# Spreading routing weights in TensorE's row halves, and doubling the detail maps in PSUM

### What is the reference?

```python
# experts of layers 1 to 3: w_dense holds the two chosen weights of each pixel, 0 elsewhere
for e in range(8):
    h = gelu(xf @ W1[e] + b1[e])
    out = out + w_dense[:, e:e + 1] * (h @ W2[e] + b2[e])

# mixer of layer 2: p, q, r, s are the four pixels of each 2x2 block
cH = (p + q - r - s) * 0.5
cV = (p - q + r - s) * 0.5
cD = (p - q - r + s) * 0.5
up = lambda t: jax.image.resize(t, (B, C, H, W), method='bilinear')
enhanced = jnp.concatenate([x, up(cH), up(cV), up(cD)], axis=1)
y = jnp.einsum('bchw,oc->bohw', enhanced, conv_w)
mean = jnp.mean(y, axis=(0, 2, 3)); var = jnp.mean((y - mean) ** 2, axis=(0, 2, 3))
out = relu((y - mean) * rsqrt(var + 1e-5) * gamma + beta)
```

### Which lines change?

The routing parts are written a second time into columns 64 to 111 of each tile of `parts`, so that the transposes give 112 rows: the 48 rows once in the lower and once in the upper half of the partitions. `select` holds the even experts in its lower and the odd ones in its upper half. The products of experts 0 to 5 are issued in pairs, one in each row half, and each pair waits for the terms of the pair before; experts 6 and 7 are issued alone.

In layer 2's mixer the normalized tile is laid out by even and odd image rows. The detail map is made transposed, with pixels of both chunks in the 128 partitions, copied to SBUF, and multiplied by a constant 64x256 doubling matrix (`up`); this product is added in PSUM to the product with w0. The VectorE steps of the doubling go, and statistics and ReLU read PSUM. Twelve idle products ahead of the statistics product become six.

```diff
-        select = sb("select", [48, EXPERTS * 128], BF16)
+        select = sb("select", [112, EXPERTS // 2 * 128], BF16)
         toeplitz = sb("toeplitz", [128, 2 * 2 * PIX])
...
+        bn_relu = mixer[2]
...
-        parts = sb("parts", [128, TILES * 48], BF16)
-        rows = sb("rows", [48, COLS], BF16)
+        parts = sb("parts", [128, TILES * 112], BF16)
+        rows = sb("rows", [112, COLS], BF16)
...
-        zpad = sb("zpad", [128, 16 * 10])
-        hpad = sb("hpad", [128, 2 * 10 * 16])
+        z_rows = sb("z_rows", [128, 128])
...
-                def wide_at(e):
-
-                    at = max(TRANSPOSE_AT + (fc > 1) + 1 + e // 2, fc * (e - 1) + 1)
-                    return at - 1 if fc == 1 and e == NE - 2 else at
-
-                def wide(e):
-
-                    if e == 0:
+                def pair_at(p):
+
+                    return max(TRANSPOSE_AT + (fc > 1) + 1 + p, 2 * fc * p + (fc > 1))
+
+                def spread(e):
+
+                    at, r = e // 2 * 128, slice(64 * (e % 2), 64 * (e % 2) + 48)
+                    mm(bank[6 + e % 2][:, :], select[r, at:at + 128], rows[r, :], start=True, stop=True)\
+                        .then_inc(S["moe_wide"], 1)
+
+                def wide_pair(p):
+
+                    if p == 0:
                         pe.wait_ge(S["route_rows"], l)
-                    if e >= 2:
-                        pe.wait_ge(S["moe_term"], (NE - 1) * (l - 1) + e - 1)
-                    mm(bank[6 + e % 2][:, :], select[0:48, e * 128:(e + 1) * 128], rows[0:48, :],
-                       start=True, stop=True).then_inc(S["moe_wide"], 1)
+                    else:
+                        pe.wait_ge(S["moe_term"], (NE - 1) * (l - 1) + 2 * p)
+                    spread(2 * p)
+                    spread(2 * p + 1)
+
+                def wide_late(e):
+
+                    pe.wait_ge(S["moe_term"], (NE - 1) * (l - 1) + e - 1)
+                    spread(e)
 
                 def wides(u, after_down):
 
-                    for e in range(NE if l else 0):
-                        if wide_at(e) == u and (fc > 1 or e >= NE - 2) == after_down:
-                            wide(e)
+                    if l == 0:
+                        return
+                    for p in range(NE // 2 - 1):
+                        if pair_at(p) == u and (fc > 1) == after_down:
+                            wide_pair(p)
+                    for e in (NE - 2, NE - 1):
+                        if (fc * (e - 1) + 1 if fc > 1 else NE - 2 + (e == NE - 1)) == u and after_down:
+                            wide_late(e)
...
-                            last = tr(bank[7][0:48, :].bitcast(BF16)[:, i * 128:(i + 1) * 128],
-                                      parts[:, i * 48:(i + 1) * 48], ident16[:, :])
+                            last = tr(bank[7][0:112, :].bitcast(BF16)[:, i * 128:(i + 1) * 128],
+                                      parts[:, i * 112:(i + 1) * 112], ident16[:, :])
...
-            norm(5, x[4], x_ready(4))
+            for j in range(INNER):
+                pe.wait_ge(S["x_ready"], x_count(4, j))
+                mm(bank[4 + j][:, 0:PIX].rearrange("p (a y w) -> p a y w", a=2, w=SIDE), P("first", "center"),
+                   chunk(x[4], j).rearrange("p (y a w) -> p a y w", a=2, w=SIDE), start=True, stop=True)\
+                    .then_inc(S["ln_centered"], 1)
+            averages(5)
             pe.wait_ge(S["l2_loaded"], 16)
             pe.wait_ge(S["corner_w"], 7)
-            for j in range(INNER):
-                pe.wait_ge(S["ln_out"], 2 * 5 + j + 1)
-                corners = chunk(normed[5], j).rearrange("p (y a x b) -> p a b y x", a=2, b=2, x=SIDE // 2)
-                for c in range(4):
-                    last = mm(bank[1 + j][:, 0:64].rearrange("p (y x) -> p y x", x=SIDE // 2),
-                              corner_w[:, c * 128:(c + 1) * 128], corners[:, c // 2, c % 2],
-                              start=c == 0, stop=c == 3)
-                last.then_inc(S["z_ps"], 1)
-            mm(bank[0][:, :], P("l2", "w0"), normed[5][:, :], start=True, stop=True).then_inc(S["w0_ps"], 1)
-            busy(12, bank[3][:, :])
+            y_ps = (bank[0][:, 0:PIX], bank[2][:, 0:PIX])
+            corners = normed[5][:, :].rearrange("p (a n b) -> p a b n", a=2, b=2)
+            in_rows = normed[5][:, :].rearrange("p (a j y w) -> p j y a w", a=2, j=INNER, w=SIDE)
+            by_row = lambda out: out.rearrange("p (y a w) -> p y a w", a=2, w=SIDE)
+            pe.wait_ge(S["ln_out"], 2 * 5 + 1)
+            mm(by_row(y_ps[0]), P("l2", "w0"), in_rows[:, 0], start=True, stop=False)
+            pe.wait_ge(S["ln_out"], 2 * 5 + 2)
+            for c in range(4):
+                last = mm(bank[1][:, 0:128], corners[:, c // 2, c % 2], corner_w[:, c * 128:(c + 1) * 128],
+                          start=c == 0, stop=c == 3)
+            last.then_inc(S["z_ps"], 1)
+            mm(by_row(y_ps[1]), P("l2", "w0"), in_rows[:, 1], start=True, stop=False)
+            pe.wait_ge(S["z_rows"], 1)
+            for j in range(INNER):
+                r = slice(64 * j, 64 * j + 64)
+                mm(y_ps[j], z_rows[r, :], P("l2", "up")[r, :], start=False, stop=True).then_inc(S["y_ps"], 1)
+            busy(6, bank[3][:, :])
             pe.wait_ge(S["bn_stats"], 1)
             mm(bank[4][:, 0:2], P("l2", "pair_mean"), bn[:, 6:8], start=True, stop=True).then_inc(S["bn_ps"], 1)
             busy(11, bank[3][:, :])
...
-            act(chunk(bn_relu, 1), chunk(bn_in, 1), ACT.Relu, bias=bn[:, 16:17], scale=bn[:, 14:15])\
+            act(chunk(bn_relu, 1), bank[2][:, 0:PIX], ACT.Relu, bias=bn[:, 16:17], scale=bn[:, 14:15])\
                 .then_inc(S["bn_out"], 1)
...
-                part = [parts[:, :].rearrange("p (g a e) -> p g a e", a=3, e=8)[:, :, n, :] for n in range(3)]
-                st.link(V.tensor_copy(part[0], g8(rt["weight"][:, :])))
-                st.link(TT(g8(rt["rem"][:, :]), g8(rt["weight"][:, :]), part[0], ALU.subtract))
-                st.link(V.tensor_copy(part[1], g8(rt["rem"][:, :])))
-                TT(part[2], g8(rt["rem"][:, :]), part[1], ALU.subtract).then_inc(S["route_parts"], 1)
+                by_tile = parts[:, :].rearrange("p (i w) -> p i w", i=TILES)
+                by_image = by_tile[:, :, 0:48].rearrange("p i (h a e) -> p i h a e", h=HALVES, a=3)
+                part = [by_image[:, :, :, n, :] for n in range(3)]
+                g28 = lambda name: rt[name][:, :].rearrange("p (i h e) -> p i h e", h=HALVES, e=8)
+                st.link(V.tensor_copy(part[0], g28("weight")))
+                st.link(TT(g28("rem"), g28("weight"), part[0], ALU.subtract))
+                st.link(V.tensor_copy(part[1], g28("rem")))
+                st.link(TT(part[2], g28("rem"), part[1], ALU.subtract))
+                V.tensor_copy(by_tile[:, :, 64:112], by_tile[:, :, 0:48]).then_inc(S["route_parts"], 1)
                 ve.wait_ge(S["route_transposed"], l)
-                V.tensor_copy(rows[:, :], bank[7][0:48, :].bitcast(BF16)[:, 0:COLS]).then_inc(S["route_rows"], 1)
+                V.tensor_copy(rows[:, :], bank[7][0:112, :].bitcast(BF16)[:, 0:COLS]).then_inc(S["route_rows"], 1)
...
+            parts_zero = st.mark(V.memset(parts[:, :], 0.0))
+            ve.wait_ge(st.sem, parts_zero)
...
-            norm(5)
-
-            zp = zpad[:, :].rearrange("p (b y x) -> p b y x", b=2, x=10)
-            hp = hpad[:, :].rearrange("p (b y x) -> p b y x", b=2, y=10)
-
-            def scaled(j):
-                ve.wait_ge(S["z_ps"], j + 1)
-                return st.mark(TS(zp[:, j, :, 1:9], bank[1 + j][:, 0:64].rearrange("p (y x) -> p y x", x=8), 1.0 / 32,
-                                  None, ALU.mult))
-
-            def side_edges(j, after):
-                ve.wait_ge(st.sem, after)
-                st.mark(V.tensor_copy(zp[:, j, :, 0:1], zp[:, j, :, 1:2]))
-                return st.mark(V.tensor_copy(zp[:, j, :, 9:10], zp[:, j, :, 8:9]))
-
-            def widened(j, after):
-                ve.wait_ge(st.sem, after)
-                st.mark(STT(hp[:, j, 1:9, 0::2], zp[:, j, :, 1:9], 3.0, zp[:, j, :, 0:8], ALU.mult, ALU.add))
-                return st.mark(STT(hp[:, j, 1:9, 1::2], zp[:, j, :, 1:9], 3.0, zp[:, j, :, 2:10], ALU.mult, ALU.add))
-
-            def top_edges(j, after):
-                ve.wait_ge(st.sem, after)
-                st.mark(V.tensor_copy(hp[:, j, 0, :], hp[:, j, 1, :]))
-                return st.mark(V.tensor_copy(hp[:, j, 9, :], hp[:, j, 8, :]))
-
-            def heightened(j, after):
-                ve.wait_ge(st.sem, after)
-                up = chunk(upsampled, j).rearrange("p (y t x) -> p y t x", t=2, x=SIDE)
-                st.mark(STT(up[:, :, 0, :], hp[:, j, 1:9, :], 3.0, hp[:, j, 0:8, :], ALU.mult, ALU.add))
-                return st.mark(STT(up[:, :, 1, :], hp[:, j, 1:9, :], 3.0, hp[:, j, 2:10, :], ALU.mult, ALU.add))
-
-            def with_w0(j, after):
-                ve.wait_ge(st.sem, after)
```

(70 more changed lines are left out.)

### What does the profiler show before the change?

The page is one execution under the profiler, slowest core; times in us unless marked ns, Lnnn a source line. Parts: engine busy times, 40 slices in busy tenths (PEclk is TensorE's granted clock), DMA queues, the critical chain, the costliest instruction groups (busy, mean ns, idle before and its releaser), DMA issues.

```text
span 206.4 us, 3091 instructions
## 1 busy us (share of the span) xinstructions
PE 195.5 (95%) x1120; PEld 91.2 (44%) x1120; DVE 126.8 (61%) x367; ACT 127.7 (62%) x213; POOL 42.5 (21%) x60
## 2 busy tenths in 40 slices
PE   7998999999999998999999999999999998699995
PEld 3654222348876764322222354533224496242222
DVE  0467879957641824954436348496475688677555
ACT  2626688646345683866667550498676684588763
POOL 7743000000000000102974000020750022020570
DMA  6999400000000000000000000000000000000001
GB/s 214 353 412 406 156 2 0 0 0 3 2 3 0 3 0 0 0 5 0 0 0 0 0 0 3 0 0 0 0 6 2 0 0 3 0 0 0 0 0 54
DMA packets 3119, 8.40 MB, mean 41 GB/s; under 512 B 550, under 2 KB 1072, under 8 KB 2976
## 3 DMA queue, kind: packets, MB, share of 16 engines
q1 hardware_dynamic: 2736, 7.60, 9.8%
q0 software_dynamic: 224, 0.46, 0.7%
q10 hardware_dynamic: 144, 0.13, 0.3%
HBM read 7.94 MB, written 0.26 MB: 40 GB/s over the span
## 4 chain that ended last, share of the span: by engine, by line
PE 79%; DVE 11%; ACT 7%; issue 2%; DVEq 0%; ACTq 0%
PE bank L367 18%; PE banks L384 9%; PE banks L295 8%; PE banks L385 7%; PE banks L560 6%; PE bank L306 4%; PE bank L300 4%; ACT hidden L732 3%; PE bank L348 3%; PE banks L521 2%; PE banks L502 2%; PE bank L617 2%; PE bank L485 2%; PE bank L329 2%; ACT rstd L694 1%
## 5 line engine op out<-in xcount | busy, mean ns | idle before, releaser
L732 ACT ACTIVATE hidden<-banks,pack_l 128x1024 f32<-128x1024 f32 (+1 forms) x43 | 44.9, 1053 | 19.5 <-PE banks L385 19.0
L367 PE MATMUL bank<-hidden,w 128*64 128x512 f32 (+1 forms) x160 | 41.4, 596 | 1.3 <-ACT hidden L732 1.3
L295 PE MATMUL banks<-idle_work 128*128 128x512 bf16 x123 | 31.7, 392 | 1.2 <-DVE idle_work L1015 1.2
L384 PE MATMUL banks<-split_x,w_hi 128*128 128x512 f16 x80 | 30.7, 384 | 0.0
L385 PE MATMUL banks<-split_x,w_lo 128*128 128x512 f16 x80 | 30.3, 379 | 0.0
L1457 POOL CAST split_x<-normed 64x256 f16<-64x256 f32 x8 | 3.9, 495 | 97.5 <-DVE normed L901 95.2
L384 PEld LDWEIGHTS banks<-split_x,w_hi 128*128 128x128 f16 x80 | 7.7, 97 | 27.2 <-issue 12.0
L690 ACT ACTIVATE squares<-bank 128x256 f32<-128x256 f32 x18 | 6.9, 383 | 20.8 <-PE bank L300 20.6
L295 PEld LDWEIGHTS banks<-idle_work 128*128 128x128 bf16 x123 | 12.2, 104 | 15.8 <-issue 4.4
L1466 POOL TENSOR_TENSOR total<-total,term 128x512 f32<-128x512 f32 x12 | 17.6, 1465 | 2.6 <-DVE term L992 2.0
L367 PEld LDWEIGHTS bank<-hidden,w 128*64 128x64 f32 x160 | 7.9, 134 | 18.7 <-issue 13.6
(11 more groups left out here) (316 smaller groups left out, 321.1 us busy)
## 6 DMA issues: line engine op xcount, KB each, us to landing
w_stage<-in_w SPq DMA_DIRECT2D x3, 512.0 KB, 13.8
w_stage<-in_w SPq DMA_DIRECT2D x1, 1024.0 KB, 11.1
conv<-in_conv SPq DMA_DIRECT2D x1, 800.0 KB, 8.2
w<-in_w SPq DMA_DIRECT2D x3, 256.0 KB, 14.0
w<-in_w SPq DMA_DIRECT2D x1, 512.0 KB, 11.1
toeplitz<-in_toeplitz SPq DMA_DIRECT2D x1, 512.0 KB, 11.7
gauss<-in_gauss SPq DMA_DIRECT2D x1, 512.0 KB, 12.9
pack_l<-in_pack_l SPq DMA_DIRECT2D x1, 373.5 KB, 14.9
```

The costliest lines, as they stand in the source:

```text
L295: mm(out, idle_work[:, 0:128], idle_work[:, 0:cols], start=True, stop=True)
L367: last = mm(out[64 * h:64 * h + 64, cut], w2[l][:, (f * NE + e) * CH:(f * NE + e + 1) * CH], hidden[v % 3][:, h * 512 + cut.start:h * 512 ...
L384: mm(out, w1_hi[l][:, at:at + 128], split_x[h][:, :], start=True, stop=False)
L732: last = act(hidden[u % 3][:, cut], both[u % 2][:, cut], ACT.Gelu, bias=P(f"l{l}", "e_b1")[:, e * fc + f:e * fc + f + 1])
```

### What were the times without the change?

| | us |
|---|---|
| time, median of 3 runs | 209.7 (209.54 to 209.79) |
| the profiled execution | 208.21 |
| its span in the trace | 206.4 |
| TensorE products, busy | 195.5 (95%) |
| TensorE weight loads, busy | 91.2 (44%) |
| VectorE busy | 126.8 (61%) |
| ScalarE busy | 127.7 (62%) |
| GpSimd busy | 42.5 (21%) |

### What happened to the run time?

Change in run time: -1.4%.

| | before | changed |
|---|---|---|
| time, median of 4 runs each | 209.75 us (209.54 to 210.10) | 206.90 us (206.68 to 207.23) |
| the profiled execution | 208.21 us | 206.68 us |
| its span | 206.4 us | 204.9 us |
| mean granted clock of TensorE | 1.000 | 0.992 |

The ratio is 0.9861, with a 95% interval of 0.9843 to 0.9879: 2.85 us less. The forecast was 206.6 us.

The account below looks back on a forecast made before the run. The prediction took TensorE to bound the kernel in the expert units and, alternating with VectorE, in layer 2's mixer. Routing 1.8 us plus mixer 1.5 made 3.3, cut to 3.1 for new hops: 206.6 us, range 205.5 to 208.1.

Parts of the forecast that it names:

- A pair costs 0.33 us instead of 0.54: Expert routing: two spreading products in different row halves overlap, so a pair costs about 0.33 us of the chain, not 0.54.
- 0.73, 0.53 and 0.53 us for the experts of layers 1, 2 and 3: Savings from paired spreading products: 0.73 us in layer 1, 0.63 each in layers 2 and 3, less perhaps 0.1.
- GpSimd's sum may keep 0.1 us: End of layers 2 and 3: GpSimd's running sum may keep 0.1 us of the 0.63 saved in each.
- The extra copy of the parts hides: Routing: the second copy of the parts hides before the transposes.
- 1.5 us from layer 2's mixer: Layer 2's mixer: statistics end near 127.0, six idle products hold TensorE until about 127.4, saving about 1.5 us; the rest stays.
- The fall of the clock as the way to slower: New layer-2 mixer chain: TensorE waits, its clock halves, two expert units take twice 2.1 us, about 210.8 us; slower 0.04.

Follow-up runs that it names:

- the one with the mixer alone: The kernel before with only the change's layer-2 mixer, routing parts, `select` and spreading products as before: 207.67 us, ratio 0.9907.

### Why was the prediction right, and where its terms were off?

The forecast was 3.1 us less, 206.6 us, and 206.9 was measured, 2.85 less. The mechanism was right. The main cause of the gain is TensorE's own path: layer 2's mixer got 1.86 us shorter, and the experts of layers 1 to 3, where pairs of spreading products now overlap, 1.62 us.

These figures come from traces cut at the first router product of each layer. Two traces show the whole: the kernel before, and the changed kernel with nine idle products more in gaps of layer 3's mixer, which kept the clock up there. Both reached layer 1's router at 83.00 us. The filled changed kernel:
```profile
83.00 1.06 PE bank L328 x8
...
132.39 1.06 PE bank L328 x8
...
179.41 1.07 PE bank L328 x8
```
The kernel before has these products at 83.00, 134.95 and 182.45. The spans are 206.4 and 202.9: 3.5 us. Such idle products in the kernel before left its three parts unchanged (router of layer 1 to that of layer 2, to that of layer 3, to the end: 51.96, 47.50, 23.96 against 51.95, 47.50, 23.95), so they cost nothing in that comparison.

That the measured 2.85 us came within 0.3 of the forecast is partly luck. The work got shorter by 3.5 us, 0.4 more than forecast, and a fall of the clock that all four executions of the changed kernel happened to have gave 1.0 of it back; what the kernel before lost to the clock in the same four executions is not on record. Run again, the same kernel took 205.45 us, 4.1 less than the kernel before beside it (209.59) and just below the forecast range of 205.5 to 208.1.

- *A pair costs 0.33 us instead of 0.54.* Right: 0.32. With both products of a pair in the lower rows, and all else as in the changed kernel, it was 0.54 again, and in traces with a steady clock 1.65 us were lost, the whole gain of the routing. So the gain is the overlap in the row halves, and neither the new order nor fewer waits. The Trainium skill, "TensorE: Matmul & The Clock Gate", section "Part 3: Packing small matmuls — row/col tiling", says that products whose tiles lie in different row groups run at the same time in the array; these runs agree, the second product of a pair adding nothing to the chain.
- *0.73, 0.53 and 0.53 us for the experts of layers 1, 2 and 3.* Slightly high: 0.68, 0.48 and 0.46. On TensorE alone the layers' last expert products start 0.70, 0.61 and 0.60 us earlier after the router product, close to the 0.73, 0.63 and 0.63 counted there. The wider transposes, which the forecast left out, take 0.04 us a layer: together with the expert product behind them 0.58 us instead of 0.54.
- *GpSimd's sum may keep 0.1 us.* Right. Of the 0.61 and 0.60 us that TensorE gained, 0.13 and 0.14 did not reach the ends of layers 2 and 3. The chain of layer 3 now runs over GpSimd's sum, and VectorE waits for it before its closing steps:
```profile
194.88 1.27 POOL total L1455
...
198.88 0.04 DVE rest L1027
```
```profile
198.88 0.69 DVE L1027 TENSOR_TENSOR rest<-rest,total 128x512 f32<-128x512 f32 x1 [0.25 <-POOL total L1455]
```
  In the kernel before VectorE did not wait there.
- *The extra copy of the parts hides.* Right: the transposes follow the expert product before them without a gap.
- *1.5 us from layer 2's mixer.* Too low: 1.86. The forecast took the stage to end with six idle products in front of the statistics product and everything behind them to stay. Up to VectorE's first step behind the statistics product it took 4.01 us from the first w0 product, and 6.01 in the kernel before from the first corner product: 2.00 less. Three things make the difference to 1.5. The first w0 product took 0.43 us and not 0.55, and the four corner products 0.94 and not 1.16, while the doubling (0.65), the copy (0.29) and the statistics (0.76) were near the forecast. The idle products end 0.36 us after the aggregate of the statistics, but VectorE waited only 0.04 us longer for the statistics product than before (0.52 against 0.48): the weights of that product are loaded from 127.17 us of the span on, while the last idle product runs until 127.48. And what follows did not stay: the ReLU's step on VectorE reads PSUM now and takes 0.54 us instead of 0.41. 2.00 less 0.13 leaves the 1.86 with which the stage ends. No run left the six idle products out; what they cost is read from these two waits.
- *The fall of the clock as the way to slower.* It came, in another place, and in the kernel before as well. Not in the new mixer chain, whose clock was 1.00 throughout, but in layer 3's mixer, which the change leaves alone. There it costs 1.0 us. In the first comparison all four executions of the changed kernel had a mean clock of 0.992; of 41 executions of the kernel before 19 had it. At 0.992 they took 209.58 to 210.54 us before and 206.68 to 207.23 with the change, about 3 us apart. At 1.000 the changed kernel took 205.24 and 205.35, but the kernel before 208.13 to 208.42 in 12 executions and 209.5 to 209.8 in 10. An equal mean clock is thus not enough to make executions alike: the start, where TensorE's first products run at half rate for a varying time (eleven took 3.83 to 4.88 us), does not show in it.

What stays open is what decides whether the clock falls. TensorE's gaps in layer 3's mixer seem to be part of it: of the kernel before and the changed one 30 of 59 executions had a mean clock of 0.992, and 1 of 14 with the gaps filled. They are not all: the kernel with both products in one row half has the same gaps and had none in eight, and neither had the one with the mixer alone in ten. The Trainium skill, "TensorE: Matmul & The Clock Gate", section "Part 1: The HAM clock gate (the 'warmup' mystery)", says that a monitor of TensorE's activity gates the array's clock between these two levels, and that the time at which it lets the clock rise varies from run to run. The traces agree: the kernel before spent 3.92 us on its first eleven idle products in one trace and 4.62 in another.

### What carries over to other kernels?

Two small products (here of 48 rows each, into different PSUM banks) can be laid one in each row half: the second cost nothing here, and a second copy of the operand in the upper partitions, made off the path, is the price, with 0.04 us a layer for wider transposes. When idle products appear in the chain, do not yet take them for a wait: compare how long the step behind them waits after its operand is ready, here 0.52 us with them and 0.48 without. Before promising a saving on TensorE, look at which other engine is next in line, because here GpSimd's sum kept 0.13 us of 0.61. When two kernels come out level though their traces differ by a known term, compare the granted clock of their executions and cut the traces at common marks before giving up the term.

### What did the hardware show that was not expected?

- The granted clock fell to 1.2 GHz after gaps of under 1 us each (0.86, 0.78 and 0.98 us). Just before, TensorE had been busy for 0.67 of 2.00 us, and the 2 us before that for 1.72. The fall lasted 3.4 us and cost 1.0 us.
- The eleven idle products at the very start took 3.83 to 4.88 us, in no relation to the kernel. All eleven in 4.88 us are 0.44 us each, while eight later ones take 1.73 us, 0.22 each. The time at which layer 1's router product ran moved with it, between 82.98 and 84.51 us. The granted clock of the trace reads 1.00 in this stretch too, so the statement that it was at the higher level everywhere in the kernel before, and every mean clock given here, leave the start out.
- A VectorE step on 128x256 float32 took 0.54 us where it reads PSUM (L1291) and 0.41 where the kernel before read SBUF (L1302), so taking the ReLU's input from PSUM costs 0.13 us:
```profile
128.96 0.54 DVE L1291 TENSOR_SCALAR mixer<-banks,bn 128x256 f32<-128x256 f32 x1
```
```profile
130.70 0.41 DVE L1302 TENSOR_SCALAR mixer<-mixer,bn 128x256 f32<-128x256 f32 x1
```
